# Recurrent layer with a binarized feed-forward gate on 8 cores: order of the first loads, place of the Bx moves in the preparation, and pieces of the last subtile

## The chip, the cores and the metric

One Trainium2 chip, all 8 NeuronCores. Each core has TensorE (PE), VectorE (DVE), ScalarE (ACT), GpSimd (POOL) and SyncE (SP), which run their own instruction lists and meet at semaphores. The cores do not talk to each other here. The metric is device time in microseconds, first to last instruction, of the slowest core; the time before is the median of three runs. A difference under about 0.2% (6.8 us) is not told from no change.

## The reference

The input x is 4 sequences of 8192 steps by 1024. One layer is computed:

```python
xn = layernorm(x)                                  # over 1024, no weights
Bx = einsum(xn, W_B) + b_B                         # 1024 x 1024
h  = 0
for t in range(8192): h = tanh(A * h + Bx[:, t])   # A: one number a channel
s  = einsum(hs, W_C) + b_C                         # 1024 x 1024
bw = mean(|w|, of its row) * sign(w)               # for w1 (4096x1024), w2 (1024x4096)
z  = gelu(xn @ bw1.T + b1) @ bw2.T + b2
y  = x + s * silu(z)
```

All of x, weights and the result are float32; the kernel multiplies in bfloat16.

## The kernel before

**Cores.** Two cores share a sequence. Core c takes sequence c // 2 and writes the first or the second half of its result (4096 rows). The recurrence runs over 8192 steps on every core (T = 8192, HALF = 4096): the first 4096 over the first half of the sequence, the next 4096 over the core's own half, with the state at step 4096 kept or cleared by a mask (`mk_sb`).

**One step.** The 1024 channels lie as 128 partitions by 8 (two groups w of 4). For each step t and group w VectorE does one scan instruction of 8 elements (L757: A times h plus Bx, interleaved in pairs), and ScalarE one tanh of 4 elements (L882). Group 0 of a step waits for the tanh of group 0 of the step before, so the two engines alternate. Everything else that VectorE and ScalarE do stands in their instruction lists between the scans and tanhs, at a step chosen ahead of time: `place(DVE_FREE, start, n)` and `place(ACT_FREE, start, n)` take the next free steps from `start`, at most one extra instruction a step and engine. Tables such as `LN_AT`, `ABS_AT`, `SIGN_AT`, `BXE_AT` say what stands at step t. TensorE, SyncE and GpSimd have their instructions in the order of the same steps, but do not keep time by them: they wait on semaphores.

**Start.** Before step 0 SyncE loads A (`a_sb`), the mask, b_B in three one-row loads, the first 128 rows of x (`xq`), b_C in three one-row loads, and W_B in eight pieces of 512 KB (`wbf[dc]`, in the rows `raw<-wbt`), then more of x. The rows of a bias are split by VectorE into three bfloat16 parts in three partitions (two operations on 3 x 1024, L708 for b_B, L722 for b_C), so that a matmul with three rows of ones adds the bias. VectorE normalizes the first 128 rows (BN_STATS L582 to xnq L594), TensorE transposes them (L945), VectorE copies them to `xsT` (L615). Even pieces of W_B are cast to bfloat16 by VectorE (L713, and half of piece 7 at L725), odd ones by ScalarE (L865). TensorE sets the bank to zero, adds the bias (L981) and for each piece dc does eight matmuls of 128 columns (L986). Both engines copy the result (Bx of the first 128 steps) to the ring `d1` (L869, L729), and step 0 can begin.

**Preparation** (steps 0 to about 1053). W1 and W2 come in 32 chunks of 1 MB into four buffers `raw`: ScalarE writes their signs (L892), VectorE takes absolute values (L796), TensorE sums them (the absolute-value groups, L1045 and L1048), and the buffer is loaded again. Meanwhile every block b of 256 steps needs its Bx: for v = 0 to 3 TensorE does a pair of output chunks at step `bx_step(b, v)` (L1031, L1034: one bias matmul and eight of 256 columns each), and ScalarE moves the pair from PSUM to the ring in six instructions (L910), whose steps are in `BXE_STEP`. The first of the six waits until both chunks are done. For blocks 1 to 4 those steps are set ahead of the signs, from `bx_step(b, v) + 16` on; later blocks are set by another line.

**Main part.** From about step 1053 on TensorE runs the feed-forward part (L1062, L1080), and from step 4096 on y is made for subtiles j of 128 rows (NJ = 32): states are copied to `hsT` (L634), TensorE multiplies them by W_C, VectorE multiplies by the gate from `qi` (L644) and adds x (L651).

**End.** The last subtile has no steps left to hide behind. TensorE puts the bias into three banks (`FIN`: columns 0 to 512, 512 to 768, 768 to 1024, L1095), does 12 matmuls on zeros that nobody reads (`warm_ps`, L1100), waits for both groups of the last states, and does 24 matmuls with W_C (L1104). VectorE multiplies (L841) and adds (L850) in pieces of 256, and SyncE stores (L535).

Of the kernel before, what the change touches and what calls it, by code (L numbers as in the profile page):

```python
# [283 lines left out]

def build_nc():
# [7 lines left out]
    bB_d = nc.dram_tensor("bB", [1, D], F32, kind="ExternalInput").ap()  # L293
    bC_d = nc.dram_tensor("bC", [1, D], F32, kind="ExternalInput").ap()
# [10 lines left out]
    with ExitStack() as ctx:  # L305
# [126 lines left out]
        def _(sync):  # L432
            sync.dma_start(out=a_sb, in_=a_d).then_inc(s_c[0], 16)
            sync.dma_start(out=mk_sb, in_=mk_d).then_inc(s_c[1], 16)
            for r in range(3):
                sync.dma_start(out=bB_sb[r:r + 1, :], in_=bB_d).then_inc(s_c[2 + r], 16)
            sync.dma_start(out=xq[0], in_=xp[0:128, :]).then_inc(s_xq[0], 16)
            for r in range(3):
                sync.dma_start(out=bC_sb[r:r + 1, :], in_=bC_d).then_inc(s_c[5 + r], 16)
# [93 lines left out]
            for n, (c0, c1) in enumerate(FIN):  # L533
# [8 lines left out]
        def _(gpsimd):  # L542
# [35 lines left out]
        def _(vector):  # L578
# [107 lines left out]
            for w in range(2):  # L686
# [4 lines left out]
            vector.wait_ge(s_c[1], 16)  # L691
            i = vector.tensor_copy(out=atab.rearrange("p (c k) -> p c k", k=2)[:, :, 1], in_=a_sb)
            i._wait_ge(s_c[0], 16)
            i.then_inc(s_pre, 1)
            i = vector.tensor_scalar(out=amtab.rearrange("p (c k) -> p c k", k=2)[:, :, 1], in0=a_sb,
                                     scalar1=mk_sb, scalar2=None, op0=ALU.mult)
            i.then_inc(s_pre, 1)
# [5 lines left out]
            for r in range(3):  # L703
                vector.wait_ge(s_c[2 + r], 16)
            for r in range(2):
                if r == 1:
                    vector.wait_ge(s_bB, 1)
# [4 lines left out]
            for dc in range(0, DC, 2):  # L712
# [435 lines left out]
```

## Time and profile before

| | |
|---|---|
| median of 3 runs | 3392.12 us (3390.29 to 3392.29) |
| profiled execution, its own time | 3378.54 us |
| its span on the slowest core, core 7 | 3377.0 us |
| spans of the 8 cores | 3367.7 to 3377.0 us |
| busy share PE, DVE, ACT | 61%, 86%, 70% |
| first scan (core 7) | 25.76 us |
| last state copied (core 7) | 3368.62 us |

The profile shows one execution, and the span is counted from the first to the last instruction of a core. Times of the profile are read from the start of the span. Busy shares are averages over all stages.

### The profile page before, as it was taken

What the parts mean: (1) busy time and instruction counts of PE and PEld (TensorE: products, weight loads), DVE (VectorE), ACT (ScalarE), POOL (GpSimd) and SP (SyncE); (2) the same over time, 40 slices, a digit from 0 to 9 for tenths busy, and PEclk for the clock granted to TensorE, in tenths of its full rate; (3) what the DMA queues carried; (4) which work ended last, traced back from release to release, by engine and by line L of the source; (5) the groups of instructions that cost most, each with busy time, mean ns of one, the idle gap of its engine ahead of it and who ended that gap; (6) DMA issues with size and microseconds to landing.
All of it is one profiled execution on the core that took longest, in us unless ns stands there. A gap on an engine that the chain in (4) does not pass through costs nothing.

```text
span 3377.0 us, 68450 instructions; the slowest of 8 cores (3367.7 to 3377.0 us)
## 1 busy us (share of the span) xinstructions
PE 2064.6 (61%) x10273; PEld 1128.7 (33%) x10273; DVE 2896.9 (86%) x21619; ACT 2357.0 (70%) x18953; POOL 54.7 (2%) x147
## 2 busy tenths in 40 slices
PE   5666754566655666665666666666666666666542
PEld 3434432333333333333333333333333333333210
DVE  8888888999999999998888888888888888888876
ACT  7888866667666776666677666666666766666665
POOL 0000000000000000000000000000000000000000
PEclk6776655778777777776778888888888788877765
DMA  5455423544444444444445454444454544444321
GB/s 182 153 176 156 141 82 87 138 137 145 132 134 127 144 132 139 131 143 127 126 132 154 135 156 133 147 147 141 151 147 135 157 137 152 147 129 150 107 79 35
DMA packets 282407, 455.96 MB, mean 135 GB/s; under 512 B 31718, under 2 KB 163046, under 8 KB 277868
## 3 DMA queue, kind: packets, MB, share of 16 engines
q1 hardware_dynamic: 280812, 449.49, 43.3%
q0 software_dynamic: 1152, 2.10, 0.5%
q14 instruction: 352, 2.88, 0.3%
q8 instruction: 91, 1.49, 0.2%
HBM read 394.83 MB, written 58.72 MB: 134 GB/s over the span
## 4 chain that ended last, share of the span: by engine, by line
DVE 68%; ACT 27%; issue 3%; PE 2%; DMA 0%; SPq 0%; ACTq 0%; DVEq 0%
DVE pk L757 41%; ACT pk L882 18%; DVE pk L777 5%; DVE pk L788 5%; ACT d L910 3%; DVE xnq L594 3%; DVE stq L582 3%; ACT stage L892 2%; ACT h_odd L926 1%; DVE pk L664 1%; DVE pk L644 1%; DVE zb L670 1%; DVE raw L651 1%; DVE qb L677 1%; DVE hsT L634 1%
## 5 line engine op out<-in xcount | busy, mean ns | idle before, releaser
L882 ACT ACTIVATE pk<-pk 128x4 f32<-128x4 f32 x16126 | 1860.5, 159 | 980.7 <-DVE pk L757 980.0
L757 DVE TENSOR_TENSOR_SCAN pk<-pk,d 128x8 f32<-128x8 f32 x16126 | 2054.0, 173 | 456.2 <-ACT pk L882 383.6
L1062 PE MATMUL pk<-xfT,w1r 128*128 128x256 bf16 x4096 | 696.0, 327 | 988.5 <-ACT h_odd L926 479.3
L1062 PEld LDWEIGHTS pk<-xfT,w1r 128*128 128x128 bf16 x4096 | 434.9, 113 | 1287.6 <-issue 1172.2
L1034 PE MATMUL pk<-xsT,wb_sb 128*128 128x256 bf16 x1984 | 328.0, 320 | 0.0
L1080 PE MATMUL pk<-w2r,h_odd 128*128 128x512 bf16 x1024 | 300.7, 430 | 6.1 <-DMA w2r<-s_d 6.1
L777 DVE TENSOR_TENSOR pk<-pk,al 128x128 f32<-128x128 f32 x1024 | 288.6, 282 | 0.0
L788 DVE TENSOR_TENSOR pk<-pk,b_sb 128x128 f32<-128x128 f32 x1024 | 288.6, 282 | 0.0
L910 ACT ACTIVATE d<-pk 128x86 f32<-128x86 f32 x744 | 230.0, 309 | 3.3 <-PE pk L1034 3.3
L1034 PEld LDWEIGHTS pk<-xsT,wb_sb 128*128 128x128 bf16 x1984 | 200.8, 112 | 85.3 <-issue 22.7
L594 DVE TENSOR_SCALAR xnq<-xq,mvq,rsq 128x128 bf16<-128x128 f32 x512 | 169.2, 332 | 0.9 <-POOL rsq L555 0.9
L969 PE MATMUL pk<-wc_sb,hsT 128*128 128x512 bf16 x496 | 165.0, 493 | 0.0
L1080 PE MATMUL pk<-w2r,raw 128*128 128x512 bf16 x512 | 155.3, 443 | 0.6 <-DMA w2r<-s_d 0.6
L892 ACT ACTIVATE stage<-raw 128x128 bf16<-128x128 f32 x512 | 154.8, 302 | 0.4 <-issue 0.4
L1080 PEld LDWEIGHTS pk<-w2r,h_odd 128*128 128x128 bf16 x1024 | 110.1, 109 | 116.1 <-issue 50.1
L1045 PE MATMUL pk<-onesd,raw 128*128 128x1 f32 x512 | 94.2, 314 | 88.9 <-DVE raw L796 88.9
L1080 PE MATMUL pk<-w2r,stage 128*128 128x512 bf16 x512 | 146.0, 427 | 0.3 <-DMA w2r<-s_d 0.3
L582 DVE BATCH_NORM_STATS2 stq<-xq 128x6 f32<-128x128 f32 x512 | 140.8, 276 | 0.5 <-DMA xq<-xp 0.5
L926 ACT ACTIVATE h_odd<-pk 128x128 bf16<-128x128 f32 x512 | 139.6, 273 | 0.0
L1045 PEld LDWEIGHTS pk<-onesd,raw 128*128 128x128 f32 x512 | 93.0, 280 | 107.5 <-issue 107.4
L945 PE MATMUL pk<-ident,xnq 128*128 128x128 bf16 x512 | 75.5, 261 | 75.9 <-DVE xnq L594 69.0
L1048 PE MATMUL pk<-raw,onesh 128*128 128x512 f32 x128 | 101.7, 941 | 0.0
(83 smaller groups left out, 1394.8 us busy)
## 6 DMA issues: line engine op xcount, KB each, us to landing
w1r<-s_d SPq DMA_DIRECT2D x512, 256.0 KB, 3.2
w2r<-s_d SPq DMA_DIRECT2D x1024, 128.0 KB, 3.2
raw<-w SPq DMA_DIRECT2D x32, 1024.0 KB, 8.0
xq<-xp SPq DMA_DIRECT2D x32, 512.0 KB, 4.4
s_d<-stage SPq DMA_DIRECT2D x64, 256.0 KB, 6.5
xq<-xm SPq DMA_DIRECT2D x32, 512.0 KB, 4.1
q_d<-qb SPq DMA_DIRECT2D x64, 256.0 KB, 2.2
raw<-xm SPq DMA_DIRECT2D x32, 512.0 KB, 5.0
```

The lines of the kernel that those rows point to most:

```text
L582: i = vector.bn_stats(out=stq[:, 6 * i_:6 * i_ + 6], in_=xq[n % 2][:, 128 * i_:128 * (i_ + 1)])
L594: i = vector.tensor_scalar(out=xnq[:, 128 * p:128 * (p + 1)], in0=xq[n % 2][:, 128 * p:128 * (p + 1)], scalar1=mvq[:, 0:1], scalar2=rsq, o ...
L757: i = vector.tensor_tensor_scan(out=u_ps[bk][t % 8], data0=h_in, data1=d1s, initial=0.0, op0=ALU.mult, op1=ALU.add)
L777: i = vector.tensor_tensor(out=cs, in0=cs, in1=al1[:, c:c + 1].to_broadcast([128, 128]), op=ALU.mult)
L788: i = vector.tensor_tensor(out=cs, in0=cs, in1=b1_sb[:, c:c + 1].to_broadcast([128, 128]), op=ALU.add)
L882: i = scalar.activation(out=h_out, in_=u_rd[bk][t % 8], func=AF.Tanh)
L892: i = scalar.activation(out=stage[c % 2][:, 128 * p:128 * (p + 1)], in_=raw[c % 4][:, 128 * p:128 * (p + 1)], func=AF.Sign)
L910: i = scalar.activation(out=d1r[:, l0 + B3[p]:l0 + B3[p + 1], ec, 1], in_=bx_ps[ec % 2][:, B3[p]:B3[p + 1]], func=AF.Copy)
L1034: i = tensor.matmul(out=bx_ps[ec % 2], lhsT=wb_sb[:, D * dc + 128 * ec:D * dc + 128 * (ec + 1)], rhs=xsT[b % 2][:, 256 * dc:256 * (dc + 1) ...
L1045: tensor.matmul(out=al1_ps[:, c:c + 1], lhsT=raw[c % 4][:, 128 * dc:128 * (dc + 1)], rhs=onesd, start=(dc == 0), stop=(dc == DC - 1))
L1062: i = tensor.matmul(out=f1_ps[g % 2], lhsT=w1r[g % 3][:, 128 * dc:128 * (dc + 1)], rhs=xfT[i_ % 2][:, 256 * dc:256 * (dc + 1)], start=(dc ...
L1080: i = tensor.matmul(out=acc[s], lhsT=hbuf[i_ % 2][k][:, 128 * s:128 * (s + 1)], rhs=w2r[n % 6], start=(k == 0), stop=(k == HC - 1))
```

## The change

SyncE's list begins with x and the eight pieces of W_B. A and b_B are issued by ScalarE, the mask and b_C by GpSimd; each bias comes as one load of three rows, already repeated on the host side. VectorE's two operations on b_B and its two on A move behind the cast of piece 0 of W_B, and TensorE's bias matmuls of the start behind those of piece 4. The two operations on b_C are cut into 16 of 128 columns and set at free steps from 300 on (`BC_AT`). The moves of Bx stay 16 steps behind TensorE for block 1 and are set 25 behind for blocks 2 to 4. The last subtile is done in four quarters of 256 columns in four banks; the warming matmuls are 10 instead of 12 and use another bank; TensorE waits for the two groups of states one after the other, and VectorE's multiply of a quarter stands ahead of the add of the quarter before.

```diff
-        for _p, _t in enumerate(place(ACT_FREE, bx_step(_b, _v) + (14 if _b > NB // 2 else 16), 6)):
+        for _p, _t in enumerate(place(ACT_FREE, bx_step(_b, _v) + (16 if _b == 1 else 25), 6)):
...
+BC_AT = {_t: _n for _n, _t in enumerate(place(DVE_FREE, 300, 16, 2))}
...
-        FIN = ((0, 512), (512, 768), (768, 1024))
-        fin_ps = [pk[5].ap(), pk[1].ap()[:, 0:256], pk[2].ap()[:, 0:256]]
-        warm_ps = pk[3].ap()
+        FIN = [(256 * n, 256 * (n + 1)) for n in range(4)]
+        fin_ps = [pk[k].ap()[:, 0:256] for k in (5, 1, 2, 3)]
+        warm_ps = pk[4].ap()
...
         def _(sync):
-            sync.dma_start(out=a_sb, in_=a_d).then_inc(s_c[0], 16)
-            sync.dma_start(out=mk_sb, in_=mk_d).then_inc(s_c[1], 16)
-            for r in range(3):
-                sync.dma_start(out=bB_sb[r:r + 1, :], in_=bB_d).then_inc(s_c[2 + r], 16)
             sync.dma_start(out=xq[0], in_=xp[0:128, :]).then_inc(s_xq[0], 16)
-            for r in range(3):
-                sync.dma_start(out=bC_sb[r:r + 1, :], in_=bC_d).then_inc(s_c[5 + r], 16)
             for dc in range(DC):
...
+            gpsimd.dma_start(out=mk_sb, in_=mk_d).then_inc(s_c[1], 16)
+            gpsimd.dma_start(out=bC_sb[0:3, :], in_=bC_d).then_inc(s_c[5], 16)
...
         def _(scalar):
+            scalar.dma_start(out=a_sb, in_=a_d).then_inc(s_c[0], 16)
+            scalar.dma_start(out=bB_sb[0:3, :], in_=bB_d).then_inc(s_c[2], 16)
...
-            tensor.wait_ge(s_q, 8 * NPS)
             tensor.wait_ge(s_u[0], T - 14)
-            for k in range(12):
-                tensor.matmul(out=warm_ps, lhsT=zero[:, 0:128], rhs=zero, start=(k == 0), stop=(k == 11))
-            tensor.wait_ge(s_ex, c_ex(j) + 2)
+            for k in range(10):
+                tensor.matmul(out=warm_ps, lhsT=zero[:, 0:128], rhs=zero, start=(k == 0), stop=(k == 9))
             for n, (c0, c1) in enumerate(FIN):
                 for dc in range(DC):
+                    if n == 0 and dc % 4 == 0:
+                        tensor.wait_ge(s_ex, c_ex(j) + 1 + dc // 4)
```

What stands in a row on VectorE before step 0, before the change (the last row is the copy of Bx to the ring `d`):

```order
L700 TENSOR_SCALAR mrow<-io_c 128x1 x2
L708 SCALAR_TENSOR_TENSOR bB_sb<-bB_sb,mrow 3x1024 x2
L582 BN_STATS stq<-xq 128x6 x8
L587 BN_AGGR mvq<-stq 128x2
L594 TENSOR_SCALAR xnq<-xq,mvq,rsq 128x128 x8
L615 COPY xsT<-pk 128x2x128 x4
L713 CAST wb_sb<-raw 128x1024 x3
L722 SCALAR_TENSOR_TENSOR bC_sb<-bC_sb,mrow 3x1024 x2
L713 CAST wb_sb<-raw 128x1024
L725 CAST wb_sb<-raw 128x512
L729 COPY d<-pk 128x128 x4
```

And with the change, on VectorE in the same place:

```order
L691 TENSOR_SCALAR mrow<-io_c 128x1 x2
L580 BN_STATS stq<-xq 128x6 x8
L585 BN_AGGR mvq<-stq 128x2
L592 TENSOR_SCALAR xnq<-xq,mvq,rsq 128x128 x8
L613 COPY xsT<-pk 128x2x128 x4
L697 CAST wb_sb<-raw 128x1024
L705 SCALAR_TENSOR_TENSOR bB_sb<-bB_sb,mrow 3x1024 x2
L708 COPY atab<-a_sb 128x8
L711 TENSOR_SCALAR amtab<-a_sb,mk_sb 128x8
L697 CAST wb_sb<-raw 128x1024 x3
L715 CAST wb_sb<-raw 128x512
L719 COPY d<-pk 128x128 x4
```

The two b_B operations moved from ahead of the normalization to between the casts of pieces 0 and 2, with the two operations on A behind them; the b_C operations are gone from here.

On TensorE the start read before (rows of one kind that follow each other are counted together):

```order
L945 MATMUL pk<-ident,xnq 128x128 x8
L977 MATMUL pk<-zero 128x512 x2
L981 MATMUL pk<-ones,bB_sb 128x128 x8
L986 MATMUL pk<-xsT,wb_sb 128x128 x64
L945 MATMUL pk<-ident,xnq 128x128 x8
```

And on TensorE with the change:

```order
L943 MATMUL pk<-ident,xnq 128x128 x8
L975 MATMUL pk<-zero 128x512 x2
L980 MATMUL pk<-xsT,wb_sb 128x128 x40
L995 MATMUL pk<-ones,bB_sb 128x128 x8
L980 MATMUL pk<-xsT,wb_sb 128x128 x24
```

The eight bias matmuls moved behind the 40 of pieces 0 to 4.

On ScalarE, at the moves of block 4's last pair (v = 3, TensorE's step 946), before (tanhs L882, signs `stage`, moves `d<-pk`):

```order
L882 ACTIVATE pk<-pk 128x4 x4
L892 ACTIVATE stage<-raw 128x128
L882 ACTIVATE pk<-pk 128x4 x4
L892 ACTIVATE stage<-raw 128x128
L882 ACTIVATE pk<-pk 128x4 x2
L910 ACTIVATE d<-pk 128x86
L882 ACTIVATE pk<-pk 128x4 x2
```

And on ScalarE with the change, up to the first move of the same pair:

```order
L880 ACTIVATE pk<-pk 128x4 x4
L890 ACTIVATE stage<-raw 128x128
L880 ACTIVATE pk<-pk 128x4 x4
L890 ACTIVATE stage<-raw 128x128
L880 ACTIVATE pk<-pk 128x4 x4
L890 ACTIVATE stage<-raw 128x128
L880 ACTIVATE pk<-pk 128x4 x2
L890 ACTIVATE stage<-raw 128x128
L880 ACTIVATE pk<-pk 128x4 x2
L908 ACTIVATE d<-pk 128x86
```

The first move of the pair stands at step 971 instead of 962, and signs stand in the steps that it left.

## Rows read from the trace of the kernel before

**Rows 1.** Page, part 4: chain that ended last, share by engine.

```profile
DVE 68%; ACT 27%; issue 3%; PE 2%; DMA 0%; SPq 0%; ACTq 0%; DVEq 0%
```

**Rows 2.** Page, part 5: busy us, mean ns | idle before, and releaser.

```profile
L757 DVE TENSOR_TENSOR_SCAN pk<-pk,d 128x8 f32<-128x8 f32 x16126 | 2054.0, 173 | 456.2 <-ACT pk L882 383.6
```

**Rows 3.** Timeline of VectorE, start: start us, us taken, instruction, [idle before <-releaser].

```profile
5.10 2.65 DVE L708 SCALAR_TENSOR_TENSOR bB_sb<-bB_sb,mrow 3x1024 f32<-3x1024 bf16 x2 [1.04 <-DMA bB_sb<-bB]
8.22 1.65 DVE L582 BATCH_NORM_STATS2 stq<-xq 128x6 f32<-128x128 f32 x8 [0.48 <-DMA xq<-xp]
...
13.75 0.88 DVE L615 COPY xsT<-pk 128x256 bf16<-128x256 bf16 x4 [0.38 <-PE pk L945]
14.55 1.28 DVE L713 CAST wb_sb<-raw 128x1024 bf16<-128x1024 f32 x2
...
22.89 0.43 DVE L725 CAST wb_sb<-raw 128x512 bf16<-128x512 f32 x1 [0.63 <-DMA raw<-wbt]
...
25.76 0.26 DVE L757 TENSOR_TENSOR_SCAN pk<-pk,d 128x8 f32<-128x8 f32 x2 [0.31 <-DVE d L729]
```

**Rows 4.** Timeline of VectorE, end of the recurrence.

```profile
3368.62 0.42 DVE L634 CAST hsT<-pk 128x128 bf16<-128x128 f32 x2 [0.15 <-ACT pk L882]
```

**Rows 5.** Timeline of SyncE's queue, start.

```profile
1.07 0.38 SPq L433 DMA_DIRECT2D a_sb<-afull  x1
...
3.16 0.36 SPq L437 DMA_DIRECT2D xq<-xp  x1
...
4.74 5.49 SPq L441 DMA_DIRECT2D raw<-wbt  x8
```

**Rows 6.** Stretch 6 to 8 us: ..., granted clock, DMA share, GB/s.

```profile
6.00:8.00 2.00, 0.00 (x0) 0.00 (x0) 1.64 (x2) 2.00 (x3) 0.00 (x0) 1.00 0.45 143
```

**Rows 7.** Timeline of TensorE, start, on core 4.

```profile
14.20 4.45 PE L986 MATMUL pk<-xsT,wb_sb 128*128 128x128 bf16 x40
```

**Rows 8.** Timeline of TensorE, start, on core 7.

```profile
15.46 3.74 PE L986 MATMUL pk<-xsT,wb_sb 128*128 128x128 bf16 x40
20.30 0.62 PE L986 MATMUL pk<-xsT,wb_sb 128*128 128x128 bf16 x8 [1.10 <-ACT wb_sb L865]
22.31 2.09 PE L986 MATMUL pk<-xsT,wb_sb 128*128 128x128 bf16 x16 [1.39 <-DVE wb_sb L713]
```

**Rows 9.** Stretch of the start with its granted clock, core 7.

```profile
18.30:21.60 3.30, 1.52 (x24) 1.17 (x21) 2.30 (x3) 1.06 (x1) 0.00 (x0) 1.00 0.92 314
```

**Rows 10.** The only DMA issues of GpSimd, by line.

```profile
L564 POOL DMA_DIRECT2D wc_sb<-wct x8: 530/602/719, 522.1 to 702.1; - x8
...
DMA to landing us min/median/max: 4.0/4.7/5.5
```

**Rows 11.** Line of the gate's multiply: ns min/median/max.

```profile
L644 DVE SCALAR_TENSOR_TENSOR pk<-pk,raw x248: 281/282/298, 1767.2 to 3357.4; 128x128 f32<-128x128 f32 x124
```

**Rows 12.** Line of the moves (0 to 600 us): idle before: us, times.

```profile
  PE pk L1034: 3.3, 2
```

**Rows 13.** Timeline of ScalarE at the longer of the two.

```profile
422.14 0.31 ACT L910 ACTIVATE d<-pk 128x86 f32<-128x86 f32 x1 [2.78 <-PE pk L1034]
```

**Rows 14.** Timeline of TensorE ahead of it.

```profile
411.50 3.55 PE L1045 MATMUL pk<-onesd,raw 128*128 128x1 f32 x16 [6.08 <-DVE raw L796]
```

**Rows 15.** Chain that ended last, end: start us, us, what.

```profile
3359.78 3.38 DMA raw<-q_d
...
3363.52 1.01 PE pk L1095 x3
3364.52 5.23 PE pk L1100 x12
3369.76 2.02 PE pk L1104 x8
...
3374.39 0.42 DVE raw L850
```

**Rows 16.** Stretches of the end with granted clock, core 7.

```profile
3363.50:3369.70 6.20, 6.18 (x16) 2.13 (x17) 3.56 (x28) 3.00 (x26) 0.00 (x0) 0.50 0.00 0
...
3370.20:3373.60 3.40, 3.30 (x23) 2.05 (x21) 1.77 (x6) 0.00 (x0) 0.00 (x0) 1.00 0.00 0
```

More of the change, by code:

```diff
@@ L690, in _ @@
             vector.wait_ge(s_pre, 5)
[L691 to L697, printed above, removed]
             for r in range(2):
@@ L702, in _ @@
             vector.wait_ge(s_mr, 2)
[L703 to L707, printed above, removed]
-                vector.scalar_tensor_tensor(out=bB_sb[0:3, :], in0=bB_hi[0:3, :], scalar=mrow[r][0:3, :],
-                                            in1=bB_sb[0:3, :], op0=ALU.mult, op1=ALU.add).then_inc(s_bB, 1)
             for i_ in range(27):
@@ L808, in _ @@
                                            ).then_inc(s_alv, 1)
+                if t in BC_AT:
+                    r, p = divmod(BC_AT[t], 8)
+                    cs = slice(128 * p, 128 * (p + 1))
+                    i = vector.scalar_tensor_tensor(out=bC_sb[0:3, cs], in0=bC_hi[0:3, cs], scalar=mrow[r][0:3, :],
+                                                    in1=bC_sb[0:3, cs], op0=ALU.mult, op1=ALU.add)
+                    if r == 0 and p == 0:
+                        i._wait_ge(s_c[5], 16)
+                    elif r == 1:
+                        i._wait_ge(s_bC, p + 1)
+                    i.then_inc(s_bC, 1)
                 if t in EV_AT:
@@ L836, in _ @@
                 take_h(w, t0, cnt, bk, p)
[L837 to L840 removed]
+            for n in range(5):
+                if n < 4:
                     i = vector.scalar_tensor_tensor(
[L842 to L846 removed]
+                        out=fin_ps[n], in0=fin_ps[n], scalar=0.5, in1=qi[j % 2][:, 256 * n:256 * (n + 1)],
+                        op0=ALU.mult, op1=ALU.mult)
+                    i._wait_ge(s_wcm, 2 * j + n + 1)
                     i.then_inc(s_r, 1)
[L848 to L852 removed]
+                if n >= 1:
+                    cs = slice(256 * (n - 1), 256 * n)
+                    i = vector.tensor_tensor(out=yo[j % 2][:, cs], in0=fin_ps[n - 1], in1=xo[j % 2][:, cs], op=ALU.add)
+                    i._wait_ge(s_r, 8 * j + n)
                     i.then_inc(s_o, 1)
@@ L978, in _ @@
                               skip_group_check=True)
-            tensor.wait_ge(s_bB, 2)
-            for ec in range(DC):
-                tensor.matmul(out=bx0_ps[0][ec], lhsT=bB_hi[0:3, 128 * ec:128 * (ec + 1)], rhs=ones[0:3, 0:128],
-                              start=False, stop=False, skip_group_check=True)
             tensor.wait_ge(s_eq, 4)
@@ L997, in _ @@
                         i._wait_ge(s_wcvD if dc % 2 == 0 else s_wcvA, dc // 2 + 1)
+                if dc == 4:
+                    tensor.wait_ge(s_bB, 2)
+                    for ec in range(DC):
+                        tensor.matmul(out=bx0_ps[0][ec], lhsT=bB_hi[0:3, 128 * ec:128 * (ec + 1)],
+                                      rhs=ones[0:3, 0:128], start=False, stop=False, skip_group_check=True)
             for t in range(T):
@@ L1089, in _ @@
             tensor.wait_ge(s_gl, 2 * NI * HC)
+            tensor.wait_ge(s_q, 8 * NPS)
             for f in range(2):
```

41 lines of the change are left out of this document (17 added, 24 removed).

## The prediction

> **What bounds the kernel now.** I read the page first, then the chain of waits, then the timelines of the start, of the one long stall and of the end. The page says that the chain that ended last is 68% VectorE and 27% ScalarE, and that its largest line is the scan [rows 1, 2]. That is the recurrence: a scan on VectorE, a tanh on ScalarE, 8192 times. The first scan starts at 25.76 us and the last subtile's state is copied at 3368.62 [rows 3, 4], so 8192 steps take 3342.9 us, 0.408 us each. TensorE, the transfers and all other vector work lie in the gaps of this chain and cost nothing as long as they fit. So the time is three things: what lies ahead of step 0 (25.8 us), steps that are longer than the rhythm, and what lies behind the last step (8.4 us). The change touches all three and not the rhythm.
>
> **A, the start.** Today SyncE's queue issues eight small loads ahead of or among the big ones; x goes out at 1.07 + 2.09 = 3.16 us and the first piece of W_B at 4.74 [rows 5]. From 6 to 8 us the DMA engines are only 0.45 busy, with x nearly done and W_B not yet flowing [rows 6]. VectorE waits for x at 8.22 and for the last piece of W_B at 22.89; from there to the first scan it is 2.87 us [rows 3]. After the change x is issued at 1.07 and the first piece of W_B some 0.4 us later (a slot of that queue), at 1.47: 2.09 us and 3.27 us earlier.
>
> The Trainium skill, DMA: Bandwidth & Descriptors, section "Issuing engines are not separate DMA queues", says that starting transfers from several engines saves only the issue time, since all share the same 16 engines. By it A could never exceed those 3.27 us; the 0.45 of [rows 6] says that a little more could come from the gap, but no row shows it.
>
> What sets the new start? x landed 5.06 us after its issue (3.16 to 8.22). It shared the way with six one-row loads and the half-empty stretch, so I take 0.5 off: x lands at X = 1.07 + 4.6 = 5.7 (6.1 with the old latency). From the first BN_STATS to the end of the copies into xsT VectorE needs 14.63 - 8.22 = 6.41 us [rows 3]. Then the new order: one cast of W_B (0.64), the two bB operations, which stood ahead of x's arrival and were hidden there (2.65), the two A tables (0.2 each, as the four small copies of 0.88), the cast of piece 2 (0.64). So TensorE can begin piece 2 at X + 6.41 + 0.64 + 2.65 + 0.4 + 0.64 = X + 10.74 = 16.4 us. Behind it stand seven groups of eight matmuls: pieces 2, 3, 4, the bias, 5, 6, 7. A group takes 0.89 us where 40 took 4.45 (0.11 us for 128 columns, the 1.2 GHz level) [rows 7] and 0.62 in the stretch with a granted clock of 1.00 [rows 8, 9]. From TensorE's end (22.31 + 2.09 = 24.40) to the scan it is 1.36 us [rows 3, 8].
> - All at the low level: 16.4 + 7 x 0.89 + 1.36 = 24.0, a gain of 1.75 us.
> - All at the high level: 16.4 + 7 x 0.62 + 1.36 = 22.1; but then the last piece of W_B, which lands 3.27 us earlier, is later: 22.89 - 3.27 + 2.87 = 22.5, a gain of 3.27 us.
>
> In the run of before the clock was full from 18.3 to 21.6 us [rows 9], while TensorE had been at work since 15.46 or longer [rows 8]; after the change TensorE has a hole of nearly 2 us (waiting for piece 2) in what comes before. I take the high level for about half of the seven groups: first scan at 23.3, **A = 2.5 us**. The small loads themselves are covered: bB is wanted at X + 7.05 = 12.8, mk two to three us later, bC at step 300. The two DMA issues on GpSimd (0.6 us each where it issued before [rows 10]) end near 4 us, ahead of its work on the variance at about X + 2.2 = 7.9. The bC operations, removed from between two casts, were hidden behind W_B's arrival; cut into 16 pieces of 128 they go into free slots of steps 300 to 343. An operation of the same kind and width takes 0.28 us [rows 11], and VectorE idles 383.6 us over the run for ScalarE in just these gaps [rows 2]. I take 0 (at most 16 x 0.28 = 4.5 us if no gap took any of it; a gain is excluded, since nothing leaves those steps).
>
> **B, the moves of Bx.** ScalarE's queue is in order: a move that waits for TensorE holds up the next tanh. In the whole preparation this happened twice, 3.3 us in total [rows 12]: 2.78 at 422.14 (block 4, last pair) [rows 13] and the other 0.5 us before it. In that stretch TensorE was behind: the 16 small matmuls of two absolute-value groups, after 6.08 us of waiting for VectorE, began at 411.50 [rows 14] and stood ahead of the Bx pair. The move now stands 9 steps later, 9 x 0.408 = 3.67 us, more than the longest stall. So both stalls go. What moves in exchange are weight-sign operations, by at most six or so steps, and of the 32 absolute-value groups six shift; the largest shift, group 18 from step 619 to 631, still leaves 53 steps (21.6 us) to step 684, where the chunk that reuses its buffer is first read. Nothing queued behind the moves waits for them sooner: the next pair on TensorE stands 42 steps after this one, the moves now end at 30. **B = 3.3 us** (lower bound 0.5, should the delay turn up again in front of another operation; upper bound 3.3 on this core).
>
> **C, the last subtile.** The chain shows: the last load of q lands at 3363.17, three bias matmuls 1.01, twelve warming matmuls 5.23, and the real ones begin at 3369.76 [rows 15]. But the state was ready at 3368.62 + 0.42 = 3369.04 [rows 4]: the warming overran by 0.7. After: four bias matmuls with the same number of columns (1.01), ten warming ones (10 x 0.436 = 4.36): 3363.52 + 5.37 = 3368.9, about when the first half of the state is there; the second half is no longer waited for. The granted clock was 0.50 until 3369.7 and 1.00 from 3370.2 [rows 16]. If it rises at the same point, 1.2 us at 0.218 us per 256-column matmul do 5.5 of the 32, the other 26.5 take 0.109: end at 3373.1. Behind the last one VectorE now has three operations, at 0.42 [rows 15] 1.26: 3374.3 against 3374.81. **C = 0.5 us**; bounds: 0.8 if the start is all that counts, and -2.4 if the clock stays low through all 32 (7.0 us from 3368.9, plus 1.26, ends at 3377.2).
>
> **Sum.** 2.5 + 3.3 + 0.5 = 6.3 us. The profiled execution took 3378.54 (span 3377.0 and 1.5 around it); the median of the runs shown is 3392.12, 13.6 above it, which no part of this sum explains. None of the three terms scales with the rhythm, so I subtract the difference as it is: 3392.1 - 6.3 = **3385.8 us**. A measurement here tells 0.2% (6.8 us) from nothing, so the forecast lies just inside "no change".
>
> **Rivals.**
> - *TensorE at the low clock becomes the bound of the start.* A = 1.75, C = 0.5: 5.5 in all, 3386.6. For it: 40 matmuls on another core ran at 0.11 us [rows 7], and the new order opens a hole. Against it: the core of this profile had the full clock here. The Trainium skill, TensorE: Matmul & The Clock Gate, section "What's actually happening", calls the throttled state the default which activity releases; [rows 9, 16] fit it and both hold full stretches only after TensorE had been at work.
> - *x lands sooner and W_B's flow has no gap.* X = 4.9 and the pieces gain the missing 1 us of [rows 6] too: W_B then sets the first scan, 22.5 - 1.0 = 21.5, A = 4.3; with B = 3.3 and C = 0.8, 8.4 in all: 3383.7. For it: the share of 0.45. Against it: TensorE must then have the high level all along.
> - *B does not do what it says:* the delay of TensorE only moves on, to the next absolute-value group or the first matmul of the feed-forward part, and 0.5 remains: 3.5 in all, 3388.6. For it: TensorE is busy without a break before the stall. Against it: the longest stall is shorter than the delay given. Here belongs also x landing late, squeezed by W_B right behind it (two us late costs two).
> - *Slower:* the small loads now come over queues that have not been used before. If mk or bB arrives late, VectorE stops ahead of pieces 2, 4 and 6, and all of W_B behind it. Nothing happens up to 12.8 us (bB) and 15.4 (mk); each us beyond that costs one. GpSimd's only loads took 4.0 to 5.5 us to land [rows 10], which from 3 us on gives 8. To make the whole slower it has to eat 6.3 us beyond that, so land after 22; to be slower by 0.2%, after 28, and the time would be 3399. Only the first use of a queue could do that, and no row shows one.
>
> **How the numbers follow.** Chances: forecast 0.46, low clock 0.19, early W_B 0.20, B given back or x late 0.12, slower 0.03. The other cores have smaller stalls, and if another core is slowest in the timed runs a us less is gained. Of the forecast a third lies beyond 6.8 us with the spread of the runs (2 us), of the early-W_B case nearly all: faster 0.36; slower 0.03; the same 0.61. The range from 3382.4 to 3389.6 takes in the low clock, the early W_B and the given-back case; outside are the slower one and extremes of A and C.
>
> **What would show it.** Right: the first scan at 22.5 to 24.0 instead of 25.76; VectorE's bB operations between two casts, and TensorE idle before piece 2; no wait of the Bx moves for TensorE before 430 us, and no new one longer than 0.3 us on the scan up to 460; real matmuls of the last subtile beginning within 0.4 us of the first state copy. Wrong: a scan that starts later than 24.5, a wait for a small load, a stall of 1 us anywhere between steps 324 and 1060, a low clock through the last 32 matmuls.

## The result and the profile after

| | before | after |
|---|---|---|
| median of 21 runs each, same chip | 3389.74 us (3387.68 to 3394.62) | 3385.47 us (3382.7 to 3388.7) |
| ratio of the two, with its interval | | 0.9986 [0.998, 0.9992] |

The medians differ by 4.3 us; the ratio makes it 4.7 us, between 2.7 and 6.8. The forecast was 6.3 us and 3385.8, so the time and the bracket ("within 0.2%") came out. That the time fits to 0.3 us is luck: the median before came out 2.4 us lower with 21 runs (3389.74) than with the three that the forecast started from (3392.12), and that hides a gain that was about 2 us smaller than forecast. The terms behind the sum did not all come out.

The page of the changed kernel, its first line, then the shares and the scan's group, which answer to [rows 1, 2]:

```profile
span 3383.9 us, 68469 instructions; the slowest of 8 cores (3364.5 to 3383.9 us)
...
DVE 69%; ACT 26%; issue 3%; PE 1%; DMA 0%; SPq 0%; DVEq 0%; ACTq 0%
...
L747 DVE TENSOR_TENSOR_SCAN pk<-pk,d 128x8 f32<-128x8 f32 x16126 | 2103.4, 175 | 434.8 <-ACT pk L880 290.5
```

The kernel is still the chain of scan and tanh; nothing else became the bound. The span of this profile is longer than the 3377.0 of the profile before, although the timed runs say faster. Two views explain it. The spans of the cores, after:

```profile
core 0: 3366.4 us, clock 0.769
core 1: 3383.9 us, clock 0.764
...
core 3: 3381.0 us, clock 0.761
...
core 7: 3366.5 us, clock 0.771
```

and the scan's line on core 1 and on core 4 (ns min/median/max, first and last start):

```profile
L747 DVE TENSOR_TENSOR_SCAN pk<-pk,d x16126: 155/182/266, 22.5 to 3376.0; 128x8 f32<-128x8 f32 x200
```

```profile
L747 DVE TENSOR_TENSOR_SCAN pk<-pk,d x16126: 153/181/266, 24.8 to 3357.2; 128x8 f32<-128x8 f32 x200
```

Core 1 starts 2.3 us sooner than core 4 and ends 18.8 later: 3353.5 us from the first scan to the last, 8191 steps of 409 ns, against 3332.4 (407 ns). So one span is a poor witness for a change of 5 us. I therefore compare sections of the recurrence as means over the 8 cores, from two profiles of each kernel (the second pair ran beside the experiments). "Excess" is the time of the steps of a section above the core's own rhythm.

| us, mean of 8 cores | before | after | difference |
|---|---|---|---|
| first scan starts | 24.95, 24.73 | 23.79, 23.31 | -1.3 |
| excess, steps 0 to 324 | 0.48, 0.50 | 0.96, 0.97 | +0.5 |
| excess, steps 324 to 1024 | 3.33, 3.33 | 0.15, 0.15 | -3.2 |
| excess, steps 1100 to 4090 | 0.89, 0.95 | 1.33, 1.36 | +0.4 |
| behind the start of the last scan | 8.49, 8.62 | 8.00, 8.04 | -0.5 |

These sum to -4.1, beside the 4.3 of the medians. The steps from 1024 to 1100 cost the same before and after (0.52), and those behind 4090 are not in the table. The last row rests on two profiles of each kernel, and run 4 shows that this is too few for it. The two positive rows are single steps that wait 0.2 to 0.36 us where the trace names no cause ("issue"): steps 0, 250, 1906 and 3234 after the change. Before there are as many, at steps 673, 955, 2504 and 7840, and the sums are 1.15 and 1.16 us. So they changed places and cost the same, and some 0.5 of the 3.2 us are two such waits that left that section. (The one at step 7840, 0.3 us, stands behind the sections of the table; with it the sum is -4.4.)

**The start, after.** VectorE on core 1 (start us, us, instruction, [idle before <-releaser]), to be held against [rows 3]:

```profile
5.41 1.65 DVE L580 BATCH_NORM_STATS2 stq<-xq 128x6 f32<-128x128 f32 x8 [1.61 <-DMA xq<-xp]
...
11.75 0.68 DVE L697 CAST wb_sb<-raw 128x1024 bf16<-128x1024 f32 x1
12.35 2.64 DVE L705 SCALAR_TENSOR_TENSOR bB_sb<-bB_sb,mrow 3x1024 f32<-3x1024 bf16 x2
...
15.12 1.27 DVE L697 CAST wb_sb<-raw 128x1024 bf16<-128x1024 f32 x2
...
20.05 0.43 DVE L715 CAST wb_sb<-raw 128x512 bf16<-128x512 f32 x1 [0.91 <-DMA raw<-wbt]
...
22.52 0.26 DVE L747 TENSOR_TENSOR_SCAN pk<-pk,d 128x8 f32<-128x8 f32 x2 [0.31 <-DVE d L719]
23.00 0.29 DVE L580 BATCH_NORM_STATS2 stq<-xq 128x6 f32<-128x128 f32 x1 [0.22 <-issue]
```

The steps stand as forecast: x first, the b_B operations between two casts, no wait for a small load on VectorE. TensorE on the same core:

```profile
12.49 1.03 PE L980 MATMUL pk<-xsT,wb_sb 128*128 128x128 bf16 x8 [0.72 <-DVE wb_sb L697]
15.01 3.41 PE L980 MATMUL pk<-xsT,wb_sb 128*128 128x128 bf16 x32 [1.48 <-ACT wb_sb L863]
...
20.54 0.62 PE L980 MATMUL pk<-xsT,wb_sb 128*128 128x128 bf16 x8 [0.57 <-DVE wb_sb L715]
```

The hole is there, but it is 1.48 us and its releaser is ScalarE (piece 1), not VectorE (piece 2). ScalarE on this core:

```profile
1.06 0.41 ACTq L854 DMA_DIRECT2D a_sb<-afull  x1
...
5.68 1.28 ACT L859 ACT_TABLE_LOAD   x1 [5.68 <-DMA a_sb<-afull]
6.97 7.13 ACT L859 ACTIVATE d<-a_sb 128x512 f32<-128x512 f32 x8
13.91 1.99 ACT L863 ACTIVATE wb_sb<-raw 128x1024 bf16<-128x1024 f32 x2
```

ScalarE first fills a ring with A (7.1 us) and casts piece 1 of W_B only then. A is issued at the same 1.06 us as ever, but lands 4.5 us later instead of 1.6. The views of DMA issues say so (KB, median us from issue to landing), before on core 7 and after on core 1:

```profile
a_sb<-afull SPq DMA_DIRECT2D x1, 4.0 KB, 1.6
mk_sb<-mask SPq DMA_DIRECT2D x1, 0.5 KB, 2.0
```

```profile
a_sb<-afull ACTq DMA_DIRECT2D x1, 4.0 KB, 4.5
...
mk_sb<-mask POOLq DMA_DIRECT2D x1, 0.5 KB, 7.5
```

Two stretches of core 1 point to the cause, which run 8 tests (columns: PE, PEld, DVE, ACT, POOL busy, granted clock, DMA share, GB/s); [rows 6] had a DMA share of 0.45:

```profile
2.00:4.00 2.00, 0.00 (x0) 0.00 (x0) 1.14 (x7) 0.00 (x0) 1.67 (x6) 1.00 0.96 237
...
6.00:8.00 2.00, 0.00 (x0) 0.00 (x0) 1.43 (x7) 1.99 (x3) 0.36 (x2) 1.00 0.80 242
```

From 2 us on the 16 DMA engines are nearly full. On all 8 cores of both profiles of the change A lands 0.16 to 0.32 us behind x, which is issued at 1.07; the first piece of W_B lands later (7.7 us in the mean). So A comes in with x. The granted-clock column stays at 1.00 through the start although TensorE's matmuls there run at the 1.2 GHz level (eight in 1.03 us; at 2.4 GHz 0.62), so for the start I read the level from the matmuls.

**The moves, after.** Line L908 of ScalarE on core 1 up to 600 us, which answers to [rows 12]:

```profile
L908 ACT ACTIVATE d<-pk x132: 308/311/315, 72.6 to 594.7; 128x85 f32<-128x85 f32 x88, 128x86 f32<-128x86 f32 x44
its engine sat idle before it (us, times) until:
who waited for it (us, times):
  PE pk L1030: 2.7, 1
```

No move waits for TensorE any more, here or on the other cores (the excess of steps 324 to 1024 is 0.15). The wait has turned round: TensorE waits 2.7 us once for a bank that a move still holds (2.2 to 3.6 us on every core), and nobody waits for TensorE at that point.

**The end, after.** The chain that ended last on core 1, to be held against [rows 15]:

```profile
3376.34 0.43 DVE hsT L632 x2
3376.78 3.67 PE pk L1104 x32
3380.47 0.43 DVE pk L840
3380.90 0.32 DVE raw L847
```

The matmuls begin 0.44 us after the first copy of the state. All 32 run at 0.114 us, at the full level (granted 1.00 in this stretch):

```profile
3376.80:3380.40 3.60, 3.60 (x32) 3.01 (x32) 1.95 (x5) 0.00 (x0) 0.00 (x0) 1.00 0.00 0
```

### The profile page after: what moved, and what is told of

Same layout as the page of the kernel before. It is cut to its first block, busy times and chain, and to the rows that moved or that the text cites. A ratio compares the mean times of both kernels' runs of the same rounds, so it can differ in the third digit from the quotient of the medians.

```text
span 3383.9 us, 68469 instructions; the slowest of 8 cores (3364.5 to 3383.9 us)
## 1 busy us (share of the span) xinstructions
PE 2063.3 (61%) x10280; PEld 1125.4 (33%) x10280; DVE 2923.2 (86%) x21633; ACT 2405.5 (71%) x18953; POOL 55.9 (2%) x149
## 4 chain that ended last, share of the span: by engine, by line
DVE 69%; ACT 26%; issue 3%; PE 1%; DMA 0%; SPq 0%; DVEq 0%; ACTq 0%
DVE pk L747 41%; ACT pk L880 18%; DVE pk L767 5%; DVE pk L778 5%; DVE xnq L592 4%; ACT d L908 3%; DVE stq L580 2%; ACT stage L890 2%; ACT h_odd L924 1%; DVE pk L662 1%; DVE pk L642 1%; DVE zb L668 1%; DVE qb L675 1%; DVE raw L649 1%; DVE hsT L632 1%
## 5 line engine op out<-in xcount | busy, mean ns | idle before, releaser
L880 ACT ACTIVATE pk<-pk 128x4 f32<-128x4 f32 x16126 | 1923.6, 160 | 945.4 <-DVE pk L747 838.1
L747 DVE TENSOR_TENSOR_SCAN pk<-pk,d 128x8 f32<-128x8 f32 x16126 | 2103.4, 175 | 434.8 <-ACT pk L880 290.5
L1033 PE MATMUL pk<-xsT,wb_sb 128*128 128x256 bf16 x1984 | 335.3, 325 | 0.0
L908 ACT ACTIVATE d<-pk 128x86 f32<-128x86 f32 x744 | 231.1, 311 | 0.0
```

Of the source, the lines that this page charges most:

```text
L747: i = vector.tensor_tensor_scan(out=u_ps[bk][t % 8], data0=h_in, data1=d1s, initial=0.0, op0=ALU.mult, op1=ALU.add)
L880: i = scalar.activation(out=h_out, in_=u_rd[bk][t % 8], func=AF.Tanh)
L908: i = scalar.activation(out=d1r[:, l0 + B3[p]:l0 + B3[p + 1], ec, 1], in_=bx_ps[ec % 2][:, B3[p]:B3[p + 1]], func=AF.Copy)
L1033: i = tensor.matmul(out=bx_ps[ec % 2], lhsT=wb_sb[:, D * dc + 128 * ec:D * dc + 128 * (ec + 1)], rhs=xsT[b % 2][:, 256 * dc:256 * (dc + 1) ...
```

## The experiments

A, B and C are the three parts of the forecast: the start, the moves of Bx, and the end; where a load is meant, A is the table `a_sb`. Theory: B carries most of the gain, C half a us, and the start is held back by two things that stand ahead of TensorE's matmuls, the late landing of `a_sb` (through ScalarE) and the b_B operations (through VectorE). Rivals: the parts hinder each other; the lateness of `a_sb` is a first use of ScalarE's queue; only one of the two holds the start; B only moved a stall.

The time is that of a core with a long rhythm, and it scatters by some us. So beside the ratio of the slowest cores I give a finer measure for the timed runs: for each core the median of its spans minus the median of the kernel before, timed beside it on the same chip, as a mean over the 8 cores ("by cores"). Runs 1, 5, 6, 8, 9 and 10 are one execution each; there I read the sections of the trace, not the time.

**1. The kernel before, once more (before_again).** No edit.

> The kernel before, unchanged, for a profile on the same chip as the others of this group. If the 13.6 us between its profiled execution and its timed runs come from the chip, two cores have a longer rhythm here, about 0.408 us a step against 0.406, and the span is near 3388. If they come from timing without a profile, all cores keep 0.4065 and the span is near 3377. In both cases: first scan at 24 to 26 us, one stall of 1.5 to 2.8 us on the scan near 419 us on every core, 8.0 to 9.2 us behind the last scan.

Measured: 3389.6 us in the profiled run, its slowest core at 3388.1 against 3377.0 in the first profile. The sections are the same within 0.25 us (table above). What separated the first profile (3378.5) from the timed median is thus the rhythm of a core (408.4 ns a step on its slowest core, 407.0 on that of the first profile) and nothing in the parts that the change touches.

**2. The start alone (only_start).** The load order, the two moved pairs of VectorE operations, the 16 pieces of b_C and TensorE's late bias; the rest as before.

```diff
-            sync.dma_start(out=a_sb, in_=a_d).then_inc(s_c[0], 16)
...
+            scalar.dma_start(out=a_sb, in_=a_d).then_inc(s_c[0], 16)
...
-                if dc == 4:
-                    for r in range(3):
-                        vector.wait_ge(s_c[5 + r], 16)
+                if dc == 0:
+                    vector.wait_ge(s_c[2], 16)
```

> The kernel before with the new start alone (order of the loads, b_B behind the cast of piece 0, b_C in 16 parts). By the forecast the first scan comes 2.5 us earlier on all cores and the time falls by 2.5. The rival: TensorE waits both for ScalarE's cast of piece 1 (the table of A lands late beside the big loads) and for VectorE's cast of piece 2 behind the b_B operations, so that the gain differs by core with the granted clock: first scan near 22.3 us where the clock is full, 24 to 25 where it is low, mean gain 1.2 us; time 1 to 2.5 us lower, by the slowest core.

Measured: 3390.56 us, ratio 0.9998 [0.9989, 1.0007]; by cores -0.9 us (-3.0 to 0.0 on the single cores). First scan at 23.42 in the mean, 1.4 us sooner. The forecast's 2.5 is not there; the 0.5 between 1.4 and 0.9 is within the scatter of the cores. The moves still wait, as on core 5:

```profile
  PE pk L1037: 3.2, 2
```

**3. The moves alone (only_moves).**

```diff
-        for _p, _t in enumerate(place(ACT_FREE, bx_step(_b, _v) + (14 if _b > NB // 2 else 16), 6)):
+        for _p, _t in enumerate(place(ACT_FREE, bx_step(_b, _v) + (16 if _b == 1 else 25), 6)):
```

> The kernel before with the moves of Bx 25 steps behind for blocks 2 to 4 alone. By the forecast every wait of a move for TensorE is gone and nothing comes instead: 2.1 to 3.7 us less on the cores' steps 128 to 1024, time 3 us lower. By the rival (the delay moves on) at least 1 us of it is found again on the scan between steps 324 and 1060, and the time falls by under 1.5.

Measured: 3387.32 us, ratio 0.9987 [0.9978, 0.9996]; by cores -3.2 us (-4.3 to -1.8). The excess of steps 324 to 1024 falls from 3.33 to 0.42 us, 0.28 of it an issue wait; no move waits for TensorE, and nothing comes back later (0.84 in steps 1100 to 4090 against 0.89).

**4. The end alone (only_tail).** The four quarters, ten warming matmuls, two waits for the states.

```diff
-        FIN = ((0, 512), (512, 768), (768, 1024))
+        FIN = [(256 * n, 256 * (n + 1)) for n in range(4)]
...
-            for k in range(12):
+            for k in range(10):
```

> The kernel before with the last subtile in four quarters alone. By the forecast what lies behind the last scan falls from 8.0 to 9.2 us to about 7.9, by 0.1 to 1.3 us by core, on the slowest 0.5; time 0.5 lower, which timing alone will not tell from nothing. By the rival (low clock through the 32 matmuls) it grows to more than 10 us on at least one core.

Measured: 3391.15 us, ratio 0.9998 [0.999, 1.0007]; by cores -0.2 us (-0.7 to 0.2). Behind the last scan it is 8.05 us in the profile of this run, as with the whole change (8.00 and 8.04), against 8.49 and 8.62 before. But the profiles of runs 2 and 3, which have the old end too, show 8.20 and 8.32. The mean over the four profiles with the old end is 8.4 us; over the nine with the new end and its warming (the first one after, runs 4 to 9, 11 and 12) it is 8.2, with single ones from 8.00 to 8.53. So the end gains 0.2 us, as the timed runs say. Where nothing goes wrong it is 8.1 us before and 8.0 after. In these profiles, on 11 of 32 cores with the old end and 18 of 72 with the new one, the real matmuls begin late, behind the warming or a late load of q, or part of them runs at the low level. On core 1 of run 9 they begin in time and the low level lasts into them (columns as above; 0.50 is the low level):

```profile
3363.00:3364.00 1.00, 0.91 (x4) 0.29 (x3) 0.46 (x3) 0.23 (x2) 0.00 (x0) 0.50 0.00 0
3364.00:3365.00 1.00, 1.00 (x7) 0.73 (x6) 0.00 (x0) 0.00 (x0) 0.00 (x0) 0.57 0.00 0
```

```profile
3363.63 4.25 PE pk L1104 x32
```

By cores the three parts give 0.9 + 3.2 + 0.2 = 4.3 us; the whole change gave 4.2 (run 11, on another chip). They add up within the scatter of some tenths, so no hindrance between the parts shows.

**5. `a_sb` ahead of x in SyncE's queue (a_first).** Against the changed kernel:

```diff
+            sync.dma_start(out=a_sb, in_=a_d).then_inc(s_c[0], 16)
             sync.dma_start(out=xq[0], in_=xp[0:128, :]).then_inc(s_xq[0], 16)
...
-            scalar.dma_start(out=a_sb, in_=a_d).then_inc(s_c[0], 16)
```

> The changed kernel, with A's load back at the head of SyncE's queue ahead of x (0.4 us), the rest as changed. Theory of two gates: ScalarE's table of A starts near 2.7 us and its cast of piece 1 ends near 12.3 instead of 14 to 17, but TensorE still stops ahead of piece 2, which VectorE casts behind the b_B operations; the first scan stays where it is or comes 0.4 later (mean over the cores 23.6 to 24.3). Rival, that the late table alone holds TensorE up: first scan 1 us earlier in the mean (22.8), and within 2.9 us of the last piece of W_B on all cores.

Measured: one run, 3375.6 us. `a_sb` lands at 3.05 us, ScalarE casts piece 1 three us sooner, and the first scan does not come sooner at all: 24.49 against 23.79 and 23.31 (later than the 23.6 to 24.3 that was expected). TensorE on core 0 shows where it went:

```profile
13.20 1.89 PE L980 MATMUL pk<-xsT,wb_sb 128*128 128x128 bf16 x16 [0.73 <-DVE wb_sb L698]
16.57 2.74 PE L980 MATMUL pk<-xsT,wb_sb 128*128 128x128 bf16 x24 [1.48 <-DVE wb_sb L698]
```

The same hole of 1.48 us now stands ahead of piece 2 and VectorE releases it: the forecast's hole, which the lateness of `a_sb` had covered. x also lands 1.0 us later, being behind `a_sb`.

**6. The b_B operations later (bias_late).** VectorE's b_B pair, with the two operations on `a_sb` that follow it, behind the cast of piece 4, TensorE's bias matmuls behind piece 5; the loads as in the change.

```diff
-                if dc == 0:
+                if dc == 4:
                     vector.wait_ge(s_c[2], 16)
...
-                if dc == 4:
+                if dc == 5:
                     tensor.wait_ge(s_bB, 2)
```

> The changed kernel, with VectorE's two b_B operations and the two on A behind the cast of piece 4, and TensorE's bias behind piece 5; the loads as changed. Theory of two gates: pieces 2 and 4 are cast 3 us earlier, but TensorE, which takes the pieces in order, stops ahead of piece 1 until ScalarE's cast, 14 to 17 us; first scan as in the changed kernel (mean 23.5 to 24.1). Rival, that the b_B operations alone hold TensorE up: first scan 1 us earlier in the mean (22.8).

Measured: one run, 3379.45 us, first scan at 23.44: nothing gained either. TensorE on core 1:

```profile
14.93 1.04 PE L980 MATMUL pk<-xsT,wb_sb 128*128 128x128 bf16 x8 [0.72 <-DVE wb_sb L697]
17.41 4.45 PE L980 MATMUL pk<-xsT,wb_sb 128*128 128x128 bf16 x40 [1.44 <-ACT wb_sb L863]
21.79 1.03 PE L995 MATMUL pk<-ones,bB_sb 3*128 3x128 bf16 x8
22.75 1.89 PE L980 MATMUL pk<-xsT,wb_sb 128*128 128x128 bf16 x16
```

The hole of 1.44 is back ahead of piece 1, and after it TensorE is busy to the end at 0.11 us for 128 columns: on this core the low level bounds the start. Cores 0, 2 and 4 reach the first scan 2.49 us behind the last piece of W_B all the same.

**7. Both (both_gates).** The two edits together.

> Both together: A first in SyncE's queue, the b_B operations behind the cast of piece 4. Theory of two gates: TensorE keeps up with the pieces at either clock, and the first scan comes 2.5 to 2.9 us behind the landing of the last piece of W_B on all 8 cores: 22.5 to 23.2 us in the mean, 0.6 to 1.3 earlier than in the changed kernel, 1.6 to 2.2 earlier than before. Time against the kernel before: 5 to 6 us lower; against the changed one about 1, which the timing hardly tells. By the forecast of 23.3 with one gate it would gain about 0.5 more than the changed kernel or nothing.

Measured: 3382.03 us, ratio 0.9983 [0.9974, 0.9992] to the kernel before (3388.03 beside it); by cores -4.9 us. First scan at 22.71. TensorE on core 0 has no hole within the first 40 matmuls, and its full level comes early enough for the last pieces:

```profile
13.46 3.71 PE L980 MATMUL pk<-xsT,wb_sb 128*128 128x128 bf16 x40 [0.72 <-DVE wb_sb L698]
...
20.00 0.62 PE L980 MATMUL pk<-xsT,wb_sb 128*128 128x128 bf16 x8 [0.50 <-DVE wb_sb L716]
```

From the last landing of W_B to the first scan it is 2.63 us in the mean, 2.49 on six of eight cores; the change has 3.57 and 3.25, the kernel before 2.82 and 2.87. The shortest way, 2.5 us, is there on 12 of 16 cores in the two profiles of this version (runs 7 and 12), on 12 of 40 in the five that have the start of the change (the first one, runs 2, 9, 10 and 11), on none of 8 in run 5 and on 3 of 8 in run 6. So each of the two holds the start alone, and taking one away shows only the other.

**8. x waits for `a_sb` (x_after_a).** `a_sb` stays on ScalarE's queue; SyncE issues x, and W_B behind it, once `a_sb` has landed.

```diff
+            sync.wait_ge(s_c[0], 16)
             sync.dma_start(out=xq[0], in_=xp[0:128, :]).then_inc(s_xq[0], 16)
```

> The changed kernel, with SyncE waiting for A to land before it issues x. It asks why A, issued at 1.06 by ScalarE, lands at 4.8 to 7.3 us where it landed at 2.7 from SyncE. If it is the sharing with x and W_B, A lands at 2.6 to 3.0 here, with nothing else on the way. If it is the first use of ScalarE's queue, it still lands after 4.5. In the first case x is issued near 2.8 and lands near 7.5, and the first scan is 1 to 1.7 us later than in the changed kernel; in the second over 3 us later.

Measured: one run, 3387.93 us, first scan at 25.71, 1.9 to 2.4 us later than with the change (1 to 1.7 were expected). `a_sb` lands at 2.65 to 2.79 us on all cores, as it did from SyncE's queue before. On core 3, ScalarE:

```profile
1.06 0.39 ACTq L855 DMA_DIRECT2D a_sb<-afull  x1
...
2.74 1.28 ACT L860 ACT_TABLE_LOAD   x1 [2.74 <-DMA a_sb<-afull]
```

Same queue, same first use, 1.7 us: the lateness of `a_sb` in the change comes from x and W_B on the way beside it, and not from the queue.

**9. Moves 20 steps behind (moves_20).** 25 becomes 20 in the line of run 3.

> The changed kernel with the moves of blocks 2 to 4 set 20 steps behind TensorE instead of 25 (16 before). If a move costs exactly the time by which TensorE is late, the 4 steps give 1.6 us: of the stall of 1.5 to 2.8 us near step 963 there remain 0 to 1.2 us by core, now near step 967, and the smaller one at 921 is gone; excess of steps 324 to 1024 about 0.8 us in the mean against 0.15 with 25 and 3.3 with 16. If the shifted signs and sums were what freed TensorE, the excess is as with 25.

Measured: one run, 3378.09 us. The excess of steps 324 to 1024 is 0.42 us, again with an issue wait of 0.28 in it (step 719), and no move waits for TensorE. Four steps of delay (1.6 us) do what nine did, although the stall was 2.78. The rest is TensorE, here on core 5 (first scan at 22.91):

```profile
407.15 3.35 PE L1044 MATMUL pk<-onesd,raw 128*128 128x1 f32 x16 [4.35 <-DVE raw L786]
...
415.50 1.05 PE L1033 MATMUL pk<-xsT,wb_sb 128*128 128x256 bf16 x8
```

Counted from the first scan the absolute-value group begins at 384.2 us (385.7 in [rows 14]), and the last pair of block 4 ends at 393.6; before, that pair ended at 396.4. The new places of the moves shift the sign operations, with them the release of `raw`, and put that absolute-value group 5 steps earlier. The pair comes 2.7 us sooner; with 1.6 of delay that is more than the stall. The change moves the same group (to step 940 from 945), and there too the pair comes sooner: in the mean of the cores it ends 392.9 and 392.4 us behind the first scan, 395.1 and 395.4 before. So in the change a sooner TensorE and the delay of 3.67 us each cover about a whole stall.

**10. No warming (no_warm).** The changed kernel without the ten matmuls on zeros.

```diff
-            for k in range(10):
-                tensor.matmul(out=warm_ps, lhsT=zero[:, 0:128], rhs=zero, start=(k == 0), stop=(k == 9))
```

> The changed kernel without the ten warming matmuls (nobody reads their result). If they only keep the clock up, TensorE idles some 4.5 us before the last 32 matmuls, the granted clock is 0.50 when they begin, and they take up to 7.0 us instead of 3.7: 9 to 11.2 us behind the last scan instead of 8.0, time 1 to 3 us higher. If the clock does not matter here (VectorE or the store is the bound), 8.0 as before.

Measured: one run, 3383.28 us; behind the last scan 10.06 us (9.4 to 10.7 by core) against 8.0. TensorE on core 5, with the granted clock of the stretch 3372 to 3376 at 0.50:

```profile
3366.30 1.01 PE L1095 MATMUL pk<-bC_sb,ones 3*128 3x256 bf16 x4 [25.10 <-DMA raw<-q_d]
3372.01 6.24 PE L1102 MATMUL pk<-wc_sb,hsT 128*128 128x256 bf16 x32 [4.71 <-DVE hsT L632]
```

```profile
3372.00:3376.00 4.00, 3.99 (x19) 2.77 (x20) 0.81 (x3) 0.00 (x0) 0.00 (x0) 0.50 0.00 0
```

Without the warming the end is 2.0 us longer than in the change's own profiles and 1.5 longer than in those before (10.06 against 8.55); the forecast's bound for it was 2.4. With ten warming matmuls all 32 run at the full level on all 16 cores of the change's two profiles, but not on every core of the other runs with the same end (run 4): there 17 of 56 need 3.7 to 4.5 us.

**11 and 12. The change and both_gates on one chip (after_again, both_gates_again).** No edit to either.

> The changed kernel once more, beside the version with both gates open on the same chip. First scan at 23.8 in the mean of the cores, 3.6 us behind the last piece of W_B; time 4 to 5 us below the kernel before.

> The version with A first in SyncE's queue and the b_B operations behind piece 4, once more. First scan at 22.7 in the mean, 2.6 behind the last piece of W_B; 5 to 6.5 us below the kernel before and 1 us below the changed one.

Measured, beside a kernel before of 3382.03: the change 3378.82 us (3376.48 to 3381.02), ratio 0.9989 [0.998, 0.9998]; both_gates 3376.40 us (3374.91 to 3379.06), ratio 0.9984 [0.9975, 0.9992]. By cores -4.2 and -4.8 us, which agrees with -4.9 in run 7. The first scan stands at 23.31 and 23.11 (23.8 and 22.7 were expected), the distance from W_B's last landing at 3.25 and 2.68. So both_gates beats the kernel before both times, and the change by some 0.6 us by cores; the 2.4 us between the two medians lie within overlapping ranges, and the intervals of the ratios overlap too. It has the lowest times here, by less than one such measurement tells.

## Why the prediction was right, and where it was not

**A was mis-sized: 2.5 us forecast, 1.3 measured, and outside its bounds (1.75 to 3.27).** The forecast read one core, which starts late (25.76, where the mean of the cores is 24.95). Two steps failed.
- *"lands 3.27 us earlier".* I let the last piece of W_B follow its issue. It came only 1.9 us sooner (means 22.13 and 21.86 before, 20.21 and 20.06 after), as x did (7.56 and 7.62 to 5.82 and 5.72). Part of this is the core: W_B's issue moved by 3.2 us on core 7, by 3.0 in the mean. Piece 0 of W_B gained 2.4 to 2.6 us; the seven others then took 12.4 us instead of 11.8. My reading is that x and W_B are a stream that keeps the engines nearly full (shares of 0.96 and 0.80 above), so that what is gained is the idle time ahead of it, not the shift of its issue; no run tests that. Why the seven pieces took 0.6 longer is not shown. The Trainium skill, DMA: Bandwidth & Descriptors, section "Issuing engines are not separate DMA queues", says that starting transfers from more engines saves only the time of issue. The prediction took that as the ceiling; the measured gain lies below it, so the trace agrees; run 8, where `a_sb` is in time with nothing else on the way, fits the sharing of the engines that the section names.
- *"The small loads themselves are covered".* I asked when VectorE wants mk and b_B, and both were early enough (mask at 9.4 to 10.7 us in the change, wanted at 15.4). I did not ask who else wants `a_sb`. ScalarE does, for 7.1 us of work that stands ahead of its cast of piece 1. `a_sb` landed at 6.0 us in the mean instead of 2.7, and with that TensorE's hole was ahead of piece 1, with ScalarE as releaser. Runs 5 to 7 show that the forecast's own hole (b_B ahead of piece 2) was real as well, hidden behind this one. The distance from the last landing of W_B to the first scan rose from 2.85 to 3.4 us: 1.9 - 0.6 = 1.3.

The rival "TensorE at the low clock becomes the bound" held on four of the eight cores, with the hole ahead of piece 1 that it did not name: in the first profile cores 0, 2, 5 and 7 need 4.3 to 5.1 us from the last landing, against 2.49 on 1, 3 and 6. On core 5:

```profile
16.70 3.62 PE L980 MATMUL pk<-xsT,wb_sb 128*128 128x128 bf16 x32 [1.46 <-ACT wb_sb L863]
20.25 1.03 PE L995 MATMUL pk<-ones,bB_sb 3*128 3x128 bf16 x8
21.21 2.74 PE L980 MATMUL pk<-xsT,wb_sb 128*128 128x128 bf16 x24
```

24 matmuls in 2.74 us are the low level to the end. The reading of [rows 9] as a full clock says nothing by itself: the same column reads 1.00 in [rows 6], where TensorE had no matmul yet; the eight matmuls in 0.62 us of [rows 8] do show the full level. The rival "x lands sooner and W_B's flow has no gap" asked for x at 4.9 us and W_B a us sooner still; x landed at 5.8 and 5.7 in the mean, as the forecast itself had it (5.7), and W_B later than either.

**B was right within a us: 3.3 forecast; run 3 gives 3.2 by cores and 2.9 in the section.** Of that 0.5 are issue waits that left the section; with the stalls in place and the issue waits elsewhere (run 2) its excess is 2.6 in the mean. Both stalls went and nothing took their place on the scan; TensorE's one wait for a move, which the forecast had excluded, cost nothing. The reason was only half right. The forecast rested on the delay (3.67 us, above 2.78); run 9 shows that a delay of 1.6 us is enough, because TensorE itself comes 2.7 us sooner there, and in the change it comes 2.3 to 3.0 us sooner as well. That this covers the stall too was luck. I had seen that six absolute-value groups shift and had looked only at whether a shift does harm.

**C was about 0.2 us, not 0.5.** The two profiles of each kernel give 0.5, which fits the forecast by luck; the timed run 4 gives 0.2 by cores, and so do all the profiles together (8.4 to 8.2). The forecast took the warming that overran by 0.7 us on core 7 as the rule, but most cores did not have it: their matmuls began on time before the change, and they gain 0.1. In the change's two profiles the matmuls begin 0.44 us after the first copy, and all 32 run at the full level, better than the 5.5 slow ones I allowed; run 4 tells how often that fails. Run 10 puts a price on the low level: 2.0 us without any warming.

**Slower** needed a small load that lands after 22 us. The mask landed at 9.4 to 10.7, later than the 8 that the rival worked out, and still before 15.4.

**The sum** came out about 2 us too high (6.3 against 4.3 to 4.7), and most of it is A (1.2 us in the sections, 1.6 by cores). Taking the 13.6 us between the profiled run and the median (11.2 with 21 runs) as a constant was right: it was the rhythm of one core in the one and of another in the other.

## What to carry to other kernels

When a load is moved to another queue, list every engine that reads it, with the work that stands behind the read; one that is "early enough" for the engine in view can be late for a second one. A small load that gates long work can land late beside large ones; putting it ahead of them, in time, is worth trying, though here it paid only once the second wait was gone too. Where two waits end within a us of each other, removing either can show nothing: take both away in one run before calling one harmless. A few profiles of a part that varies by core and execution can agree with a forecast by luck: pool all the profiles that have the part.

## What the runs showed of the hardware that was not expected

- **Some odd cores have a longer rhythm, and which ones goes largely with the chip.** Even cores repeat scan and tanh in 405.9 to 406.5 ns a step in all profiles; odd ones take 406.3 to 406.4 or one of several longer values, 407.0 to 408.4 (means over steps 1100 to 4090 without the outliers). 2 ns a step are 16 us over 8192 steps. On the chip of runs 1 to 4 cores 1, 3, 5 and 7 were the long ones (median spans 3382.9 to 3388.8 before, the even ones 3367.0 to 3369.0), under the changed kernel in the first result cores 1 and 3 (3382.5 and 3383.6), on the chip of runs 5 to 8 mainly core 7 (3386.5), on that of runs 9 to 12 mainly core 5 (3380.5). It is not fixed: in the profiled run of before_again cores 1 and 5 of that chip took 3369.9 and 3370.2. No even core showed it in a profile or in its median. What causes it stays open.
- **A 4 KB load beside 512 KB loads** took 3.7 to 6.2 us from issue to landing and landed 0.16 to 0.32 us behind the 512 KB of x, issued at the same time; ahead of them it took 1.6. The 0.5 KB mask from GpSimd's queue took 7.5 on core 1, from SyncE's ahead of the large loads 2.0.
- **Waits of 0.2 to 0.36 us with no cause in the trace** stand at a handful of steps, the same on all cores of a kernel, and move when instructions move; their sum did not change here (1.15 and 1.16 us).
- **The low level lasted into the last 32 matmuls on some cores and not on others of one execution** (3.65 us for all 32 on most cores, up to 4.5 on others; run 4), with the same ten warming matmuls ahead of them.
